# A new order of work on every engine, with 5 filler matmuls in place of 130

**Profile.** How to read it: one execution, slowest core, us unless ns; L and a number is a source line. 1 busy time by engine, 2 the same in 40 slices (tenths; PEclk the granted TensorE clock), 3 DMA queues, 4 the chain that set the end, 5 groups by cost and what they waited for, 6 DMA issues and landing times.

```text
span 595.0 us, 15523 instructions
## 1 busy us (share of the span) xinstructions
PE 539.0 (91%) x5896; PEld 391.4 (66%) x5896; DVE 439.4 (74%) x1070; ACT 447.1 (75%) x1176; POOL 391.2 (66%) x239
## 2 busy tenths in 40 slices
PE   6888999999899999999999999998979998989822
PEld 5667666686578766776765757667665786767702
DVE  3949999868857568575546678636897589979786
ACT  3276779867997898698698788789778985955714
POOL 2010689897959899999786899893849444433221
PEclk9999999999999999999999999999998999999875
DMA  9900000102000300200200200200000300000000
GB/s 312 378 2 11 19 19 22 39 3 53 10 2 3 74 19 3 63 1 2 64 1 14 51 1 3 58 17 20 3 2 1 93 21 2 1 19 2 1 18 19
DMA packets 12955, 21.50 MB, mean 36 GB/s; under 512 B 1489, under 2 KB 7505, under 8 KB 12753
## 3 DMA queue, kind: packets, MB, share of 16 engines
q1 hardware_dynamic: 12448, 20.25, 11.4%
q10 hardware_dynamic: 432, 0.25, 0.2%
HBM read 12.11 MB, written 1.05 MB: 22 GB/s over the span
## 4 chain that ended last, share of the span: by engine, by line
PE 51%; ACT 21%; DVE 16%; issue 7%; POOL 5%; DMA 1%; DVEq 0%; ACTq 0%; POOLq 0%
PE ps L841 5%; ACT probs_l L1087 5%; PE ps L910 4%; PE ps L754 4%; PE ps L769 4%; PE ps L899 3%; PE ps L935 3%; PE ps L888 3%; PE ps L869 3%; PE ps L881 2%; PE ps L702 2%; PE ps L942 2%; PE ps L854 2%; DVE neg_max L1246 2%; ACT probsT L1020 2%
## 5 line engine op out<-in xcount | busy, mean ns | idle before, releaser
L624 POOL TENSOR_TENSOR inv_norm<-guarded,minus_half 128x16 f32<-128x16 f32 x32 | 93.3, 2914 | 26.0 <-DVE guarded L1398 25.9
L1087 ACT ACTIVATE probs_l<-ps,neg_max_l 128x128 f32<-128x128 f32 x256 | 90.5, 392 | 10.1 <-DVE neg_max_l L1405 9.8
L640 POOL TENSOR_TENSOR probs_l<-probs_l,row_sum_l 128x1024 f32<-128x1024 f32 x32 | 60.6, 1897 | 23.0 <-DVE row_sum_l L1413 23.0
L628 POOL TENSOR_TENSOR rot_a<-rot_a,rot_b 128x1024 f32<-128x1024 f32 x32 | 75.6, 2363 | 0.0
L1389 DVE TENSOR_TENSOR rot_a<-ps,rot 128x512 f32<-128x512 f32 x64 | 43.8, 685 | 38.8 <-ACT squares L1070 35.0
L841 PE MATMUL ps<-w_qkv,hT_l 128*128 128x512 f32 x128 | 63.2, 605 | 1.1 <-DVE probs L1250 0.6
L633 POOL TENSOR_TENSOR rot_a<-rot_a,inv_norm 128x1024 f32<-128x1024 f32 x32 | 61.0, 1905 | 2.9
L1087 ACT ACTIVATION_READ_ACCUMULATOR probs_l<-ps,neg_max_l 128x1 f32 x256 | 59.5, 232 | 0.0
L1020 ACT ACTIVATE probsT<-ps 128x512 f32<-128x512 f32 (+1 forms) x96 | 44.7, 534 | 13.2 <-PE ps L754 12.8
L1001 ACT ACTIVATE probs<-probs 128x1232 f32<-128x1232 f32 x32 | 39.6, 1239 | 19.2 <-DVE probs L1255 11.7
L1405 DVE TENSOR_REDUCE neg_max_l<-ps 128x4 f32<-128x512 f32 x64 | 41.4, 683 | 12.6 <-PE ps L869 12.3
(11 more groups left out here) (162 smaller groups left out, 1350.5 us busy)
## 6 DMA issues: line engine op xcount, KB each, us to landing
v_win<-v_win SPq DMA_DIRECT2D x56, 128.0 KB, 2.3
bias_t<-score_bias SPq DMA_DIRECT2D x1, 2464.0 KB, 17.1
layer_w<-layer SPq DMA_DIRECT2D x2, 900.0 KB, 10.4
w_qkv<-wqkv SPq DMA_DIRECT2D x2, 768.0 KB, 9.7
v_flat<-value_tables SPq DMA_DIRECT2D x4, 272.0 KB, 2.7
x_res<-x SPq DMA_DIRECT2D x4, 256.0 KB, 6.8
probs_l<-rot SPq DMA_DIRECT2D x1, 768.0 KB, 6.9
out<-x_res SPq DMA_DIRECT2D x3, 256.0 KB, 2.2
```

Source lines behind the costliest of these rows:

```text
L624: g.tensor_tensor(inv_norm[:, t], guarded[:, t], minus_half, ALU.pow).then_inc(norms_inverted.sem, 1)
L628: g.tensor_tensor(rot_a[:, t], rot_a[:, t], rot_b[:, t % 2], ALU.add).then_inc(rot_added.sem, 1)
L640: g.tensor_tensor(w, w, row_sum_l[:, t].unsqueeze(2).to_broadcast([P, LH, P]), ALU.mult).then_inc(probs_ready.sem, 1)
L1087: last = a(probs_l[:, t % 2, tile(hd)], ps.bank(it, "S", t, half)[:, tile(c)], ACT.Exp, bias=neg_max_l[:, t, hd:hd + 1], accum_out=row_sum ...
```

**Timings so far.**

| | before |
|---|---|
| measured time, median of 3 | 598.77 us (598.45 to 598.80) |
| the profiled execution's own time / its span | 596.89 / 595.0 us |
| PE (matmul) busy | 539.0 us, 91% |
| PEld (weight load) busy | 391.4 us, 66% |
| ACT busy | 447.1 us, 75% |
| DVE busy | 439.4 us, 74% |
| POOL busy | 391.2 us, 66% |
| chain that ended last | PE 51%, ACT 21%, DVE 16%, issue 7%, POOL 5% |
| granted TensorE clock, mean over the span | 0.972 |

**Computes.**

```python
x = x + L0_xattn(layernorm(x), ctx, ...)         # cross attention, 16 heads of 8, 77 keys, with biases
x = x + L0_ffn(layernorm(x), ...)                # 2 layers: windowed self attention (8 heads of 64,
                                                 # window 64, look back, rotary, l2 norms), then gated GELU FFN
x = x + L1_xattn(layernorm(x), ctx, bias, w_out) # q, k, v are the inputs themselves; a bias on the logits
x = x + L1_ffn(layernorm(x), ...)                # rmsnorm, int8 activations, ternary weights, GELU, twice

def cross(q, k, v):                              # both cross attentions
    logits = einsum('bhqd,bhkd->bhqk', q, k)     # (+ bias in the second)
    return einsum('bhqk,bhkd->bhqd', softmax(logits / sqrt(8)), v)

def layer(x):                                    # twice in L0_ffn
    h = shift_token(x); q, k, v = split(h @ wqkv)
    q, k = rotary_xpos(l2norm(q) * qs, l2norm(k) * ks)
    x = x + local_attention(q, k, v) @ wo
    a, g = split((layernorm(shift_token(x)) * lg + lb) @ w1 + b1)
    return x + (a * gelu(g)) @ w2 + b2
```

**Patch.** The sequences of all five queues are replaced, and so is the list of banks. Each stream's units are the same, in the same order within the stream, except that there are 5 K units and not 130: three among the first 12 units, two near unit 565 of 607. No function is touched. The tensor sequence is given whole; of the others the first and last lines.

```diff
@@
-WARM = [Warm(CROSS[0], 0, 40), Warm(CROSS[-1], 1, 90)]
+WARM = [Warm(CROSS[0], 0, 5)]
@@
 ORDER = {
     "sync":
-        "Z4 L2 U4 L1 U8 L1 U16 L1 U4 L1 Z3 W1 Z1",
+        "Z4 L2 U4 L1 U5 L1 U19 L1 U4 L1 Z3 W1 Z1",
     "gpsimd":
-        "X4 Z1 X2 P9 Z1 P3 U2 X2 P5 U1 P2 U1 P2 Z1 P1 U1 P1 F1 P1 F2 P2 U1 P4 U1 P1 U1 P6 U1 P1 F1 P1 F1 U1 P1 F1 P1 U1 "
...
-        "F2 X2 Z1 X3 Z2 X1 Z1 X1 Z2 W1 Z1 W2 Z1 W1 Z1",
+        "X4 Z1 X2 P7 Z1 P2 U1 P3 U1 X1 P3 U1 P2 U1 P1 Z1 P3 F1 P1 F1 P1 F1 P2 U1 P2 U1 P3 U1 P1 U1 P1 X1 P5 F1 P1 F1 U1 "
...
+        "U1 Z1 X1 U1 X1 Z1 P1 U2 X2 Z2 F2 X1 Z1 F1 X1 Z1 X2 Z2 X2 Z1 X1 Z2 W1 Z1 W3 Z2",
     "tensor":
-        "X1 V1 Z1 X1 K2 X1 Z1 X4 K19 V3 X2 K3 V4 X3 V9 K2 V1 X1 V1 X1 V1 X4 V5 X2 V1 K2 V3 X3 P1 V4 P3 V5 P1 X1 U1 V1 X1 "
-        "V1 P1 X2 V1 X1 V2 T1 X1 P1 T1 V3 U1 X1 U1 P2 T1 V4 T1 V1 X2 U1 P1 X2 K1 T1 V4 P2 V4 P4 V1 U1 V1 T1 U1 T1 P2 V1 "
-        "X1 U1 T1 X1 T1 U1 V1 U1 V1 U1 T2 U1 K2 U1 K2 U1 X2 P1 F1 X1 U1 X1 P3 U3 V1 T2 V1 F1 V1 P2 X2 V3 F4 U1 T2 F2 U2 "
-        "V1 P2 T1 V1 F1 X2 U1 V4 P2 U1 T1 V1 U2 P2 U1 T1 U1 T1 P1 F1 T2 U4 V3 P1 U1 V1 T2 V1 U1 F1 V1 U1 P1 V1 T2 P1 F2 "
-        "U2 P1 T1 P2 U1 F4 P2 T1 P2 U1 T2 U1 F1 P1 U5 F1 P1 U1 T1 U2 T1 P1 U1 P2 K9 T2 U1 F1 P2 U1 F6 T2 U1 P2 F1 U1 T1 "
-        "U3 F1 U2 T1 P1 U1 T1 U2 T1 P3 T1 U2 F1 P1 U1 T1 K4 T2 F4 U1 P2 U1 F2 U5 T2 F1 P4 F1 U1 T1 U1 T1 X1 P2 U1 X1 F1 "
-        "X1 U1 X1 F4 U1 X1 F1 U1 F1 T2 F1 V3 X1 P1 X1 V1 T1 U1 T1 P1 U1 P2 U2 P1 F1 U2 T1 U1 V3 U1 X1 V1 U1 V4 X1 V1 F1 "
-        "K1 T1 P1 F6 T1 P1 V3 F1 U1 T1 V1 T1 U1 V1 U1 X1 P1 V1 X1 P1 X2 V1 X1 U2 T1 U1 T1 V3 U1 X2 V1 F1 V3 X2 T1 V1 T2 "
-        "V1 Z1 F1 V3 Z3 V1 F1 Z1 F5 U3 F1 U1 V3 U1 T1 V1 T1 X1 U1 Z4 U1 V1 T1 V1 X2 Z1 U2 X2 U1 V1 U1 K2 U1 V3 U1 V4 F1 "
-        "X1 V1 Z1 X3 Z4 K1 F1 K8 F6 K6 F1 V2 Z3 V1 Z1 V5 Z1 V1 X1 V1 X4 V1 K2 V1 K14 V3 X2 V4 X2 V1 K18 V4 Z1 V1 Z2 V1 Z2 "
-        "K32 V3 Z2 V2 Z1 V1 Z1 V1 Z1 V1 W3 Z3 W3 Z3",
+        "X1 V1 X1 Z2 X2 K1 X1 K1 X1 K1 X3 V3 X1 V4 X1 V4 X1 V6 X2 V1 X3 V3 X1 V2 X1 V4 X3 V1 P1 V1 X1 V3 P2 V1 U1 P1 V3 "
+        "P1 V1 X1 U1 V1 X1 V1 X1 P1 X1 V1 P1 V1 X1 T1 X1 T1 V3 X1 P1 V1 T1 V2 P1 V1 T1 V2 X1 P1 U2 X2 P1 V1 P1 U1 V2 T1 "
+        "V1 X1 P1 V1 T1 V3 P2 V1 U1 V1 T1 P1 V1 U1 X1 P1 T1 X1 V1 U1 P1 U1 T1 V1 U2 T1 U1 X2 U1 P1 X1 T1 F1 V1 X1 P2 U1 "
+        "V2 U1 T1 X1 U1 P2 F1 U1 X1 V1 T1 V1 F1 T1 F1 V1 F1 V1 U1 F1 P2 T1 F2 P1 V1 U2 T1 V1 F1 X1 U1 P1 T1 V1 U1 T1 U1 "
+        "P1 V1 U1 P1 V1 P1 U1 V1 X1 T1 U1 T1 P2 F1 V3 U1 T1 U2 V1 T1 V1 U2 V1 P1 U1 T1 F1 V1 U1 T1 P1 T1 P1 F1 U2 P1 T1 "
+        "U1 F2 U1 P1 T1 F1 P2 U1 F1 U1 T1 P1 F1 U3 P1 T1 U1 P1 U1 P1 T1 F1 U1 P1 F1 U1 P1 T1 P1 U1 T1 F1 U1 F5 T1 P1 U1 "
+        "T1 P1 F1 P1 U1 F1 P1 T1 U1 T1 U2 P1 T1 U3 F1 T1 U1 P1 T1 U1 P1 U1 P1 T2 U1 P1 U1 F1 U1 T1 U1 F1 U1 F2 U1 P1 F2 "
+        "P1 U1 T1 F1 T1 F1 U1 F1 U1 T1 U1 P1 T1 U1 P1 X1 P3 X1 U1 X1 P1 F1 U1 T1 F3 U1 F1 X1 U1 F2 X1 T2 F1 V3 X1 U1 V1 "
+        "U1 P1 X1 T1 U1 P2 T1 U1 V2 T1 P1 U2 P1 F1 V1 U3 V1 X2 U1 F1 V3 F1 P1 F4 T1 F1 V1 T1 V2 F1 T1 V1 P1 V1 U1 T1 V1 "
+        "X1 V1 U1 X2 P1 V1 U1 P1 V1 U2 T1 U1 X1 T1 X1 U1 V3 X2 V1 F1 U1 T1 V2 U1 V1 X1 T2 V1 F1 Z1 F1 X1 F1 Z3 F1 V1 F2 "
+        "U1 V1 Z1 F1 V1 U1 V1 F1 V1 U1 V3 T1 V1 X1 T1 U1 Z1 V1 Z1 T1 Z2 U1 X1 Z1 U1 X2 U1 X1 V1 X1 U2 V1 U2 V3 F1 V1 X1 "
+        "Z1 V1 X1 V1 Z2 V1 Z1 X1 Z1 F1 V1 F7 V4 Z4 V4 Z1 V1 X1 V1 X3 V2 X1 V1 X1 V1 K1 V2 X2 K1 V1 Z1 V2 Z2 X1 Z2 V9 Z1 "
+        "V1 Z1 V1 Z2 V2 Z1 V2 W3 Z3 W2 Z2 W1 Z1",
     "scalar":
-        "X5 V1 X1 V6 X1 V4 X2 V4 X1 V1 X2 V1 X1 V3 X1 V3 Z1 V1 X1 P1 V4 P1 X2 P1 X1 V4 X1 P2 U1 V1 X1 V1 P1 T1 X1 P1 V3 "
...
-        "V1 Z3 V4 X1 V1 X1 V1 X1 V3 X1 V5 X1 V3 Z1 V2 Z4 X1 V3 Z2 V1 Z2 V1 W1 Z1 W2 Z2 W2 Z2",
+        "X5 V3 X1 V4 X1 V4 X1 V1 X1 V3 X2 V1 X1 V1 X1 V3 X1 V3 Z1 V1 X1 P1 V2 P1 X1 V2 P1 X2 V2 P1 V2 P1 X1 V1 X1 U1 P1 "
...
+        "V1 W1 Z1 W2 Z2 W2 Z2",
     "vector":
-        "X2 V1 Z4 X4 Z1 X5 V1 X1 V1 X2 V1 X1 V1 X1 Z1 X3 P1 X2 P1 V1 P2 X1 P2 V1 P1 X1 P1 X3 P2 T2 X1 V2 Z1 P3 T2 X1 P1 "
...
-        "Z1 X1 Z2 X1 Z8 V2 Z1 V1 Z1 W1 Z1 W2 Z1 W2 Z2 W2 Z1 W1 Z1 W1 Z2 W1 Z1",
+        "X1 Z1 X1 Z1 V1 Z1 X9 V1 Z1 X1 Z1 V1 X2 V1 X2 V1 Z1 X3 P1 X2 V1 P3 X1 P3 V1 X2 P1 X2 V1 T1 P2 V1 T1 X1 Z1 P1 U1 "
...
+        "W1 Z1",
...
 BANK_TURNS = (
-    "012344456701324566666666666666666666701324555567015367204152034111672503416725034106743100025106274531054310627514062714"
...
+    "012345670023314456702314531467104267534120673451207634531204762301652340710652176345620175621470623147536203675204135273"
...
```

More of the change, by code:

```diff
@@ L144 @@
     "sync":
-        "Z4 L2 U4 L1 U8 L1 U16 L1 U4 L1 Z3 W1 Z1",
+        "Z4 L2 U4 L1 U5 L1 U19 L1 U4 L1 Z3 W1 Z1",
     "gpsimd":
[4 rows of a table removed]
[4 rows of a table added]
     "tensor":
[11 rows of a table removed]
-    "scalar":
[10 rows of a table removed]
-    "vector":
[8 rows of a table removed]
[13 rows of a table added]
+    "scalar":
[12 rows of a table added]
+    "vector":
[10 rows of a table added]
 }
 BANK_TURNS = (
-    "012344456701324566666666666666666666701324555567015367204152034111672503416725034106743100025106274531054310627514062714"
[L188 to L194, removed]
+    "012345670023314456702314531467104267534120673451207634531204762301652340710652176345620175621470623147536203675204135273"
+    "064527361204536214571205471035627062714320571430157360271605247360517326051732460731506273061450251042731527316527034267"
+    "542163721564201367413574632107261345067435026743507431502631042653714203716342634026425710364720364572106437105243705614"
+    "025637164310251763425634025670235106751423675042647645067061430527160453160234571230462354071547104671267104672104367521"
+    "045213765041326571034657126302567302573602574274316704231574203157260347261304571230657123065743016573401624057160457153"
+    "760536107453602513476510347652103765201465210436217536704216704261753402576012734560172456017345621734506217345062417335"
+    "06273341530461530152746301527463105274630152674"
 )
```

**Estimate beforehand.** The prediction took TensorE to bound the middle, with DVE the limit at the start and dependent steps pacing the end. Its terms were 598.8 - 8 - 3 - 6 + 9, about 591 us, range 574 to 606 us.

**Outcome.** The kernel now needs 2.7% less time.

The new kernel took 584.12 us (median of 4, 579.45 to 588.52), the old one beside it 598.61 us. The ratio is 0.9733, with a 95% interval of 0.9677 to 0.9789: faster by 14.5 us by the medians and by 16 us by the ratio. The profiled execution was the slowest of the new kernel's four (588.52 us, span 586.6) and the ratio leaves it out, so the two traces differ by 8.4 us of span only.

What follows compares the result with a forecast made beforehand.

Steps and rivals of the forecast that it cites:

- TensorE full in the middle, so 8 us of filler time is gained: Between 60 and 480 us TensorE is full, so 8 of the fillers' 9.0 us of busy time count as gained.
- A filler costs twice the busy time of its second matmul, L952: Whole run: a filler is two matmuls, so its busy time is twice L952's; 9.0 us between 60 and 480 us.
- A finer order closes small waits, 3 us: Between 60 and 480 us: the finer interleaving of real units closes small waits of TensorE, a gain of 3 us.
- The start gains 6 us: First 60 us: fillers take 16.6 us, mostly in waits for data; removing them gains 6 us, an estimate.
- The clock falls in the last part and costs 9 us: From 480 us on: without fillers the clock falls towards 1.2 GHz, costing about 8 to 10 us, summed as 9.
- The strongest rival: Clock falls for the whole tail, 19 us lost, start gains nothing: about 609 us; chance of slower by over 0.2%: 0.30.

Runs made afterwards that it cites:

- The coarser kernel: New kernel with only the tensor queue of the middle laid coarser by 74 moves of one unit by 1 to 4 places: 656.55 us, ratio 1.0984.

**Why the prediction was right in its direction and wrong in its steps.**

The main cause of the measured gain is the new order of work in the middle of the run, between the first windowed projection and the seventh attention output: 374.9 us before, 359.8 us after. In the middle it is the order and not the missing fillers. With the old order and no fillers at all the kernel took 604.25 us, 1.4% more than before, with a middle of 378.0 us; with the new order and 28 or 111 fillers the middle stayed at 359.9 and 359.8 us. TensorE stood idle for 9.2 us of the old middle, for 13.5 us without its fillers and for 3.8 us of the new one.

Over the whole run the order alone is not enough. With 111 of the 130 fillers kept, the new order took 594.62 us, a ratio of 0.9965: its 15 us in the middle are lost again to a start about 5 us later and a last part of 170.8 us against 161.7. Only without the 83 late fillers does the gain remain (585.71 us with the 28 of the start, 584.12 with 5 in all). Leaving fillers out costs the old order 1.4% and gains the new one 1.5 to 2.3%. Against the old order without fillers, the new kernel with its 5 stands at 0.9733 / 1.0136, or 0.960.

Faster was forecast and came, and 584.12 us lies in the range of 574 to 606. But the forecast was a gain of 8 us where 14.5 to 16 came. The step that failed is the one on the middle: a TensorE that is full there, with 8 us to gain from the fillers' own time and 3 from the order. The fillers there gave nothing and the order 15 us. Of the other terms, the start had the wrong sign, and the cost of the clock did not come in the new order.

- **TensorE full in the middle, so 8 us of filler time is gained (missed).** Taking only the 19 fillers of the middle out of the old kernel gave 598.42 us, ratio 1.0028: nothing gained. They stood in waits: nine of them between 257.75 and 260.01 us were replaced by a wait of 2.10 us for ACT's copy of qT_l, and the idle time of the whole middle rose by 4.3 us, about what 19 fillers take. The figure of 59.38 busy us in 60 misled. It counts each matmul from start to end (0.27 us for a filler), while the next one starts 0.11 us later, so short waits between dependent matmuls look busy. That such hidden waits are part of the 15 us is argued from this and not measured. Three other readings spoke against a full TensorE as the only limit and were not used: only 51% of the chain that ended last lay on it, POOL was itself busy for 56.03 of the 60 us in which the prediction gave it slack, and in the middle DVE waited 33.9 us for ACT's squares and POOL 22.9 us for DVE. After the change the chain is 76% TensorE, and those waits are 13.3 and 0.3 us.
- **A filler costs twice the busy time of its second matmul, L952 (missed).** The queue gives a filler 0.22 us at full clock, not the 0.48 us that twice 31.34 us over 130 fillers comes to. In a run of fillers one L952 lasts 0.27 us and the next starts 0.22 us later, so L952 alone already covers the time of the pair.
- **A finer order closes small waits, 3 us (a gain from the order did come; its size was far too small).** Of the 11 us forecast for the middle, 8 were to come from the fillers and 3 from the order; the order gave 15.1 us, under 3 us of which is work put behind the end of the middle (an estimate). That the order matters by this much and more is shown twice: 74 moves of at most 4 places in the new tensor queue, with the banks that go with them, made it 656.55 us, and moving twelve projection units up by at most 3 places in the old kernel made it 608.06 us. That it is the fineness that closes the waits is not shown.
- **The start gains 6 us (missed, wrong sign).** It lost 6.1 us: the first copy into hT_l came at 64.56 us and not at 58.42. This is the order's doing: with the new order and the old fillers of the start, the clock was 1.00 and not 0.92 over the first 60 us, and the copy still came at 63.33 us; without fillers the old order has it at 59.20 us.
- **The clock falls in the last part and costs 9 us (right for the old order, missed for the new one).** With the old order and no fillers the last part went from 161.7 to 169.1 us, with a granted clock of 0.94 from 480 to 540 us and 0.67 from 540 to 600, against 1.00 and 0.76. The new order has the low clock too (0.91 and 0.73) and yet took 162.3 us. So its last part is 7 us shorter than the old order's without fillers, with 2 fillers of its own. With the fillers of the start in both, putting 83 fillers back into the last part raised the clock from 480 to 540 us from 0.91 to 1.00 and made that part 11.2 us longer (8.9 us by the medians); 32 of them held the queue for 7 us in front of work that was ready.

The sum by the traces is +6.1 - 15.1 + 0.6 = -8.4 us; that it equals the forecast is chance, and the medians are 14.5 us apart. The strongest rival, slower by 10 us because of the clock in the last part, took 9 us as the gain of the middle where the sum had 11. Slower with a lower clock in the last part did happen in the old order without fillers (604.25 us), though the clock there was 0.94 and then 0.67 and not at the lower level throughout. The new order did not become slower.

What stays open: which moves of the new order make the 15 us, on which queue, and what the new list of banks has to do with it. Feeding ACT's squares of the projections earlier was the likeliest single mechanism. Moving twelve projection units up in the old kernel did not cure that wait and so leaves it open: DVE's wait fell from 33.9 to 27.9 us while TensorE came to wait 5.3 us for hT_l and POOL's wait for DVE grew from 22.9 to 30.5 us.

**What to carry to other kernels.**

Before counting removed matmuls as gained time, look at what the chain of waits holds and at the start-to-start gap of the matmuls, not at the busy share: a TensorE that was 91% busy, with a chain that lay on it for 51% only, left room for 15 us in 375. Filler matmuls were worth something here only where the queue would wait; they have to be looked at anew with every change of order, as 83 fillers that went with a shorter last part in one order (161.7 against 169.1 us) cost 9 to 11 us in another. A hand-laid order of in-order queues that depend on one another is a joint solution: a few local moves that shorten the wait one looks at can lose more elsewhere.

**What the runs showed that was not expected.**

The clock can fall without a long idle stretch. In the new kernel's trace TensorE was busy for 8.16, 8.10 and 9.34 of 10 us, with no idle gap over 1.1 us from 30 us to the fall, and its granted clock fell to 0.5 at 50.9 us for 10.2 us:

```profile
30.00:40.00 10.00, 8.16 (x122) 6.71 (x125) 8.25 (x28) 8.28 (x17) 1.47 (x2) 1.00 0.01 2
40.00:50.00 10.00, 8.10 (x84) 6.05 (x75) 7.01 (x18) 4.29 (x8) 1.48 (x1) 1.00 0.00 0
50.00:60.00 10.00, 9.34 (x66) 6.62 (x69) 6.07 (x22) 3.89 (x7) 1.22 (x2) 0.54 0.06 14
```

The old kernel did the same kind of work with 8.16 and 9.45 busy us in the last two of these stretches and kept 1.00. Missing fillers alone do not explain the fall: the old order without any had 8.32, 8.10 and 9.07 busy us in the three stretches and kept 1.00 too. The coarser kernel, with the same start as the new one, had the fall again (0.53 from 50 to 60 us). What decides it stays open.

The row for the first microseconds also says 1.00 in both kernels, but there a filler matmul lasts 0.42 us and not 0.27, so the engine still ran at 1.2 GHz. In the new order with 111 fillers a filler matmul at 549.96 us, under a granted clock of 0.50, lasts 0.42 us too. TensorE before, start and length:

```profile
18.76 0.42 PE L952 MATMUL ps<-masks 128*128 128x256 bf16 x1
...
23.87 0.27 PE L952 MATMUL ps<-masks 128*128 128x256 bf16 x1
```
